# Matmuls of the identity in five waits of TensorE, in a two-layer vision tower with two mixtures of experts

### What is the reference?

```python
h = patches @ W.T ; h = concat([cls, h], axis=1)              # (32, 50, 192)
h = h + scan_block(layernorm(h))        # lam_t * s + Bu_t over 50 tokens, gelu(y) * gate
# layer 1, experts: top 2 of 8, hidden 768
gates = top2(softmax(x @ Wg))
h = h + sum_e gates_e * (relu(x @ W1_e + b1_e) @ W2_e + b2_e)  # x = layernorm(h)
# layer 2, attention: 12 heads of 16, complex scores
sr = (qr.kr + qi.ki) / 4 ; si = (qi.kr - qr.ki) / 4
h = h + softmax(sqrt(sr*sr + si*si)) @ v
# layer 2, experts: top 1 of 8, hidden 64
h = h + p_max * (gelu(x @ w1_e + b1_e) @ w2_e + b2_e)
```

### Which lines change?

A helper multiplies the identity with itself, 128 x 128 by 128 columns in float32, and leaves the product in a bank that nothing reads. It is called at five places in TensorE's stream: 14 times into bank 7 ahead of the expert rows, behind waits for the last turned tokens and all scatters; 20 times into bank 7 at the border of the layers, behind waits for VectorE's last hidden tiles and the first gathered chunk; 8 times into bank 5 ahead of scores 2 and 8 times behind scores 3 (ahead of the turns for the next chunk), in chunk 0 alone; and 12 times into bank 0 in the last chunk, behind a wait for its last squares. Nothing is removed and nothing else is moved.

```diff
+                def keep_awake(bank, times):
+
+                    for _ in range(times):
+                        pe.matmul(ps[:, bank, 0:P], ident[:, :], ident[:, :], start=True, stop=True)
+
+                pe.wait_ge(xT_done[1], 2 * PARTS)
+                for u in range(2):
+                    pe.wait_ge(scattered[u], moves_to(PARTS, u))
+                keep_awake(7, 14)
+
                 def turn_rows(v, n):
...
+                pe.wait_ge(hidT_dve_done, MOE_TILES)
+                pe.wait_ge(gathered[0][0], 16)
+                keep_awake(7, 20)
                 pe.wait_ge(kk_map_done, 1)
...
                         hidden(c - 1, 0, range(3))
+                    if not later_ffn:
+                        keep_awake(5, 8)
                     scores(c, 2)
                     if later_ffn:
                         turned_choice(c - 1)
                     scores(c, 3)
+                    if not later_ffn:
+                        keep_awake(5, 8)
                     if later_ffn:
                         pe.wait_ge(onehotT_done, c)
...
                     if more:
                         queries_keys(c + 1, EARLY[c])
+                    else:
+                        pe.wait_ge(squares_done, TILES * c + TILES)
+                        keep_awake(0, 12)
                     if later_ffn:
                         outputs(c - 1, 0)
```

### What did one profiled run look like?

How to read it: one execution, slowest core, us unless ns; L and a number is a source line. 1 busy time by engine, 2 the same in 40 slices (tenths; PEclk the granted TensorE clock), 3 DMA queues, 4 the chain that set the end, 5 groups by cost and what they waited for, 6 DMA issues and landing times.

```text
span 513.3 us, 11253 instructions
## 1 busy us (share of the span) xinstructions
PE 432.6 (84%) x3762; PEld 354.0 (69%) x3763; DVE 271.1 (53%) x917; ACT 206.3 (40%) x424; POOL 90.8 (18%) x117
## 2 busy tenths in 40 slices
PE   5969999966329999999999925867999999997986
PEld 5858886955229989899999923545657666664744
DVE  7253856744514444445454547378485663745711
ACT  1314344531113434435354511364483286258230
POOL 1010407263531122131212211000000000000000
PEclk9978999965558999999999986969999999999999
DMA  7980961410131111121211235000000000000000
GB/s 250 324 337 0 316 233 36 137 51 24 62 88 32 37 46 54 29 67 36 59 43 46 55 113 154 1 1 2 3 2 25 1 3 0 26 3 1 1 24 25
DMA packets 29720, 35.26 MB, mean 69 GB/s; under 512 B 9275, under 2 KB 24891, under 8 KB 29687
## 3 DMA queue, kind: packets, MB, share of 16 engines
q1 hardware_dynamic: 26038, 29.47, 18.4%
q0 software_dynamic: 3072, 4.95, 2.8%
q10 hardware_dynamic: 576, 0.40, 0.2%
HBM read 27.04 MB, written 9.14 MB: 70 GB/s over the span
## 4 chain that ended last, share of the span: by engine, by line
PE 68%; DVE 10%; ACT 8%; issue 5%; POOL 3%; DMA 3%; SPq 1%; DVEq 1%; POOLq 0%; ACTq 0%
PE ps L816 11%; PE ps L784 9%; PE ps L840 5%; PE ps L795 5%; PE ps L667 5%; PE ps L961 4%; PE ps L647 4%; PE ps L949 3%; PE ps L852 2%; PE ps L881 2%; POOL xs_dram L595 2%; PE ps L698 2%; PE ps L866 2%; PE ps L916 2%; ACT squares L1149 2%
## 5 line engine op out<-in xcount | busy, mean ns | idle before, releaser
L816 PE MATMUL ps<-w,hidT 128*128 x384 | 65.4, 327 | 0.0
L816 PEld LDWEIGHTS ps<-w,hidT 128*128 128x128 f32 x384 | 62.0, 190 | 0.4 <-issue 0.4
L784 PE MATMUL ps<-xsT,low_now 128*128 128x128 f32 x384 | 52.1, 287 | 1.8 <-ACT xsT L1081 0.9
L625 POOL DMA_INDIRECT ys_dram<-ys,y_place_now x32 | 31.1, 972 | 122.4 <-DVE ys L1550 117.6
L1105 ACT ACTIVATE hidT<-ps,b_act_now 128x128 f32<-128x128 f32 x96 | 28.2, 364 | 57.9 <-issue 52.8
L784 PEld LDWEIGHTS ps<-xsT,low_now 128*128 128x128 f32 x384 | 46.5, 196 | 7.1 <-ACT xsT L1081 2.7
L647 PE MATMUL ps<-ident,x_tok 128*96 128x128 f32 x128 | 22.2, 328 | 31.2 <-DVE x_tok L1314 29.8
L583 POOL TENSOR_TENSOR rstd<-meanvar,eps 128x4 f32<-128x4 f32 (+1 forms) x18 | 3.6, 201 | 244.5 <-DVE meanvar L1307 139.6
L667 PE MATMUL ps<-w_tok,patches 128*128 128x192 f32 x192 | 40.1, 369 | 5.8 <-DMA patches<-in_patches 5.8
L647 PEld LDWEIGHTS ps<-ident,x_tok 128*96 128x96 f32 x128 | 17.2, 150 | 38.0 <-issue 34.2
L1535 DVE TENSOR_SCALAR hidT<-ps,b_dve_now 128x128 f32<-128x128 f32 x96 | 27.7, 345 | 28.5 <-PE ps L795 28.2
(11 more groups left out here) (206 smaller groups left out, 752.6 us busy)
## 6 DMA issues: line engine op xcount, KB each, us to landing
patches<-in_patches SPq DMA_DIRECT2D x6, 768.0 KB, 7.0
w<-in_W SPq DMA_DIRECT2D x8, 576.0 KB
xs<-xs_dram SPq DMA_DIRECT2D x36, 96.0 KB
w_low<-in_W_low SPq DMA_DIRECT2D x8, 384.0 KB
patches<-in_patches SPq DMA_DIRECT2D x4, 384.0 KB, 4.2
w_high<-in_W_high SPq DMA_DIRECT2D x8, 192.0 KB
y_first<-ys_dram SPq DMA_DIRECT2D x4, 384.0 KB, 3.6
y_second<-ys_dram SPq DMA_DIRECT2D x4, 384.0 KB, 4.3
```

The source lines that it names most:

```text
L625: nc.gpsimd.indirect_dma_start(out=ys_dram[:, :], out_offset=bass.IndirectOffsetOnAxis(ap=y_place_now[v][:, 0:1], axis=0), in_=ys[v][:, :] ...
L784: mm = pe.matmul(ps[:, 4 + 2 * v + m // 3, P * (m % 3):P * (m % 3) + P], low_now[v][:, P * m:P * m + P], xsT[v][:, 0, :], start=(starts an ...
L816: mm = pe.matmul(ps[:, 2 * v + 1, 0:D], hidT[v][:, m, :], w2[:, bass.ds(experts[v], 1), D * m:D * m + D].rearrange("p e n -> p (e n)"), st ...
```

### What were the times without the change?

| | |
|---|---|
| median of 3 runs | 516.04 us (516.03 to 524.86) |
| the profiled execution | 515.05 us, span 513.3 us from the first to the last instruction |
| mean granted TensorE clock | 0.912 of full speed |
| busy share of the span | PE 84%, PEld 69%, DVE 53%, ACT 40%, POOL 18% |
| chain that ended last | PE 68%, DVE 10%, ACT 8%, issue 5%, POOL 3%, DMA 3% |

### What happened to the run time?

Faster: a run takes 1.0% less time than it did.

| | before | changed |
|---|---|---|
| median of nine runs each | 520.89 us (516.03 to 525.14) | 512.05 us (507.84 to 514.08) |
| span of the profiled execution | 513.3 us | 506.1 us |
| mean granted TensorE clock | 0.912 | 0.936 |

The ratio of changed to before is 0.9896, 95% interval 0.9856 to 0.9936: 1.0% less, or 5.4 us of 520.89. That is within 2% of no change and outside the noise. The two medians lie 8.8 us apart, which is 1.7%: each ratio in this document leaves out runs that are over 1.5% above the fastest of their kernel, and the medians hold all runs. The forecast was 514.0 us, 2.0 us less than before. The median lies in the stated range of 510.5 to 518.0, and the gain is more than twice the forecast one by either count. The nine runs of before include the three that gave its 516.04 us.

What follows compares the result with a forecast made beforehand. TensorE, busy in most slices but at half clock in places, was taken to bound the kernel. Terms of -1.2, -1.2, 0.0 and +0.1 sum to -2.3, less 0.3 taken back: -2.0 from 516.04, so 514.0 us, range 510.5 to 518.0.

Steps and rivals of the forecast that it cites:

- more is won than this trace shows: Rival: unprofiled executions lose the clock behind the last scores or regain it late at the border; 511.0 us, 12%.
- Price of a fill: All fills: a multiplication is two records, each 0.236 us at 1.2 GHz or 0.125 at 2.4 GHz; 124 records in all.
- Part 1: Ahead of the expert rows: fill ends 1.5 us late but the dense work runs warm; -1.2 us (-0.7 to -1.7).
- Part 2: Border of the layers: fill hidden by the norm, first turn to wk block runs warm; -1.2 us (-1.0 to -2.0).
- Part 3: First scores, two fills: gain if the clock holds, loss if not; taken as 0.0 us, bounds -1.2 and +1.5.
- all-warm case: First scores: the clock holds, the first fill is hidden and the turns run at full clock; -0.9 us.
- the rival's mechanism: First scores: the clock falls ahead of the first fill, which runs cold and costs 0.5 to 2.0 us; 25%.
- Part 4: Behind the last scores: clock already at 1.00, 24 warm records fit the idle 3.0 us, nothing won; +0.1 us.
- The 0.3 taken back: Later stretches with short idle: shifted by the change, the clock can fall where it held; 0.3 us off the gain.
- The bound of 5.2 us on the whole gain: Whole kernel: the Trainium skill's page puts warm-up under 1% of a typical kernel, so the gain stays below 5.2 us.
- fills don't raise the clock: Rival, all fills: they are pure work at 0.236 us a record, +9.3 us in sum, 525.4 us; 5%.
- the change does nothing: Rival, whole kernel: the clock's rises come by chance when they would anyway; 516.0 us, 5%.

Runs made afterwards that it cites:

- e11_no_end: The changed kernel without its last fill, the 12 multiplications behind the last scores: median 517.70 us, ratio to before 0.9926.
- e8_early: The changed kernel with the expert rows' fill moved ahead, waiting for the table of tiles and multiplying 18 times: 510.80 us, ratio to before 0.9840.
- e7_rows8: The changed kernel with 8 instead of 14 multiplications ahead of the expert rows: 510.29 us, ratio to before 0.9834.
- e10_best: The changed kernel with more fills in the last parts, 14 multiplications at the table and 8 behind the scatters: median 506.98 us, ratio to before 0.9766.
- e9_parts: The changed kernel with more fills from 105 to 149 us, 20 at the table replacing the 14 behind the scatters: 508.66 us, ratio to before 0.9824.

### Why was the prediction right, and what was mis-sized?

The median of 512.05 us lies in the range, but not near the centre, and the range was met with some luck. It hung on a median of three runs for before, 516.04; all nine make it 520.89. From the nine the same range would have been 515.4 to 522.9, and 512.05 lies below that. The ratio's 5.4 us just fit the most that the range allowed, 516.04 to 510.5, and the 8.8 us between the medians don't. Of the cases that the prediction priced, the measured time is nearest to *more is won than this trace shows* (511.0, given 12%). The mechanism was right: the fills raise the clock, and the dense work behind them runs at full clock. The sizes were wrong in these terms.

- **Price of a fill, and its rise.** 28 records took 5.1 us (144.10 to 149.22) where 5.45 were worked out, 40 took 6.3 where 6.9 were. The rises came after 4.0 and 3.3 us, in the bounds of 3.1 and 5.2; over all profiles, fills that began at half clock saw it rise 3.0 us (e11_no_end) to 5.4 us (e8_early) after their start.
- **Part 1, -1.2 forecast, -2.2 measured.** The delay of 1.5 us was right (149.22 against a landing at 147.76), and the dense part of 4.48 us (4.54 measured). The term that was mis-sized is the piece from turn to dense product: 1.7 us forecast, 0.84 measured, because a wait of 1.1 us ahead of the dense product vanishes when the turns stand behind a late fill (e7_rows8, e8_early). The step "loses about 0.3 of its turns" knew only the clock. The upper bound of the part (-1.7) was too small for this.
- **Part 2, -1.2 forecast, -1.1 measured**, by its own steps: fill not late, 3.84 to 2.70 us. The profile of before was the mildest here: four others without this fill took 4.16 to 4.52 us, and all eight with it 2.7. So in most executions the part gives 1.5 to 1.8 us, which the bound of -2.0 had allowed for.
- **Part 3, 0.0 forecast, -1.1 measured.** The all-warm case came about (-0.9 forecast): the clock held and the first fill was hidden. Up to VectorE's last shift the stage gave 0.8 us (13.1 us from the first scores before, 12.3 now), and the exponentials behind it the other 0.3. VectorE isn't the bound there yet: its last shift at 336.48 still waits 0.45 us for ScalarE's root. The clock held in seven of the eight profiles with these fills. The other is e11_no_end: the clock fell at 329.2, 0.7 us ahead of the first fill, and rose again at 332.6 inside the stage, which took 22.0 us, 0.1 more than before and 1.2 more than with the clock held. So the rival's mechanism exists, at its cheap end (+0.5 was forecast for a rise within the fill), but "near even" was too dark a reading of the 0.8 us between 333.29 and 334.1.
- **Part 4, +0.1 forecast.** Right for the profiled pair, wrong for the kernel: four of six profiles without this fill lose 4.4 to 5.5 us there. I read one execution as the rule. The rival of more being won named this place and direction, but priced it at 1 to 2 us, and gave it 12%: L961 and the attention behind it are all TensorE's, 11.0 us of dense chain, and 10 to 14 us at half clock cost 4.4 to 5.5.
- **The 0.3 taken back** for a fall elsewhere: the changed kernel's profile shows none behind 305.1.
- **The bound of 5.2 us on the whole gain** that the prediction names didn't hold. The ratio's gain is 5.4 us, and e10_best gains 2.3%, which is 12 us.
- **The rivals.** That fills don't raise the clock fell (525.4 forecast). That the change does nothing fell by the interval.

The centre was 2.0 us of gain, the measured ratio makes 5.4 us. The two parts that were mis-sized (1.0 us in part 1, 1.1 us in part 3) and the end's (4.5 us in about two executions of three, so some 3 us, an estimate from the six profiles) make 5.1 us. They cover the missing 3.4 us and more. Of the 6.8 us that are missing by the medians, they and the border's 0.3 to 0.6 leave about 1 us. How much each part gives in the mean of many executions isn't shown, since the stages come from single profiled ones.

### What carries over to other kernels?

An idle wait of a few microseconds on TensorE can cost more behind it than in it, if dense work follows on the chain: here 4.4 to 5.5 us behind a wait of 3 us. A fill is free as long as the wait covers it at half clock. Even 1.5 us late it won 2.2 us here, where much dense work followed. One profile shows one pattern of clock falls: before pricing such a wait at nothing, look at the same wait in several executions, or price its fall by the dense work behind it. A fill belongs near the work that it serves: with 2.1 to 2.8 us between its end and the dense work the clock held (e7_rows8, e8_early, e10_best), with 3.2 us in e9_parts it fell again, each in one execution.

### What did the runs show of the hardware?

- The clock falls and rises at other places in other executions, also where the code is the same. Before took 510.93 to 525.01 us over 35 runs in one session, and its faster runs mostly have the higher mean clock (0.918 in the fastest, 0.899 in the slowest); that the clock is all of this spread isn't shown. With the fills the spread was smaller: 6.2 us over nine runs, against 9.1 us over the nine of before in that session. In the wait behind the last scores, about 2.95 us idle without a fill, or within 1.4 us behind it, the clock fell in four profiles; in two it held.
- Turns of the identity raise the clock as products do: 4.0 and 3.6 us into the turns, 4.0 and 3.3 us into the products, at the expert rows and at the border.
- TensorE's time from first turn to first dense product is 1.97 to 2.00 us at either clock when the turn waits for its data, and 0.84 us when it is queued 1.4 to 2.0 us behind other work; 1.26 us when queued 0.85 us behind it.
- The sparse operand (an identity) did not keep the clock from rising.
- In the first scores of before the clock fell at 334.1, though no idle time of TensorE ahead of it since 330.25 was longer than 1.3 us: it was busy 1.79 of 3.8 us.
